# Attention of a fused transformer block: 24 of 32 maxima computed inside qkv, score banks paired from unit 9, and the turn of the outputs moved behind the next four units' last values

**Profile.** One profiled execution on the slowest core, in us unless ns is written; L12 is line 12 of the kernel. 1 busy time (PEld: TensorE's weight loads), 2 busy tenths in 40 slices (PEclk: granted clock), 3 DMA queues, 4 the chain that ended last, 5 costly groups with the idle time before them and its releaser, 6 DMA issues.

```text
span 398.4 us, 10250 instructions
## 1 busy us (share of the span) xinstructions
PE 373.5 (94%) x4035; PEld 243.4 (61%) x4035; DVE 262.6 (66%) x771; ACT 207.0 (52%) x436; POOL 133.1 (33%) x152
## 2 busy tenths in 40 slices
PE   8999999999988999999986888799999999999996
PEld 4665545556544777677654555577656666656675
DVE  2688885677688866664475354568897958475552
ACT  4356454443134788988884576656675243231200
POOL 6029999989543900002120000036300101001130
PEclk9999999999999999999998899999999999999999
DMA  5999200000000134441145120000000000000011
GB/s 167 289 336 267 90 2 3 2 18 2 2 0 16 30 50 72 63 61 33 41 47 51 14 29 2 2 2 2 2 1 2 30 16 17 29 17 29 16 46 45
DMA packets 44021, 19.34 MB, mean 49 GB/s; under 512 B 36605, under 2 KB 42337, under 8 KB 43848
## 3 DMA queue, kind: packets, MB, share of 16 engines
q1 hardware_dynamic: 43974, 18.69, 20.2%
HBM read 13.89 MB, written 4.73 MB: 47 GB/s over the span
## 4 chain that ended last, share of the span: by engine, by line
PE 72%; DVE 16%; ACT 7%; issue 4%; DVEq 0%; ACTq 0%
PE psum L1030 14%; PE psum L1046 13%; PE psum L600 7%; PE psum L901 6%; PE psum L955 4%; PE psum L706 2%; PE psum L860 2%; PE psum L969 2%; ACT stage L1170 2%; PE psum L1007 2%; DVE MX L1444 2%; PE psum L941 2%; PE psum L718 2%; DVE scratch L1414 2%; PE psum L662 2%
## 5 line engine op out<-in xcount | busy, mean ns | idle before, releaser
L1030 PE MATMUL psum<-scratch,W 128*128 128x512 f16 (+1 forms) x252 | 57.9, 379 | 0.0
L1046 PE MATMUL psum<-W,big 128*128 128x288 f16 x432 | 55.1, 286 | 0.0
L1266 ACT ACTIVATE big<-psum 128x512 f32<-128x512 f32 x36 | 21.3, 597 | 57.3 <-PE psum L1030 52.5
L901 PE MATMUL psum<-WQ,scratch 128*128 128x288 f16 (+1 forms) x336 | 49.1, 286 | 1.6 <-DVE scratch L1435 1.2
L1046 PEld LDWEIGHTS psum<-W,big 128*128 128x128 f16 x432 | 42.2, 98 | 12.9
L594 POOL TENSOR_TENSOR X<-X,scratch 128x288 f32<-128x288 f32 x16 | 13.5, 856 | 83.6 <-DVE big L1595 83.6
L1214 ACT ACTIVATE big<-psum 128x1024 f32<-128x1024 f32 x32 | 32.3, 1024 | 17.2 <-PE psum L941 17.2
L1030 PEld LDWEIGHTS psum<-scratch,W 128*128 128x128 f16 (+1 forms) x252 | 24.6, 98 | 25.6
L901 PEld LDWEIGHTS psum<-WQ,scratch 128*128 128x128 f16 (+1 forms) x336 | 31.0, 98 | 10.2 <-issue 2.5
L589 POOL TENSOR_TENSOR X<-X,big 128x288 f32<-128x288 f32 x16 | 13.0, 826 | 70.2 <-ACT big L1241 69.9
L600 PE MATMUL psum<-ident 128*32 128x192 f32 (+3 forms) x124 | 35.7, 372 | 0.0
(11 more groups left out here) (230 smaller groups left out, 770.7 us busy)
## 6 DMA issues: line engine op xcount, KB each, us to landing
X<-in_x_dram SPq DMA_DIRECT2D x4, 576.0 KB, 15.4
value_rows<-scratch SPq DMA_DIRECT2D x16, 144.0 KB, 2.4
out_dram<-big SPq DMA_DIRECT2D x16, 144.0 KB, 1.7
big<-in_L_cond_W_dram SPq DMA_DIRECT2D x1, 2268.0 KB
big<-in_L_cond_ada_w_dram SPq DMA_DIRECT2D x2, 864.0 KB, 18.0
big<-value_rows SPq DMA_DIRECT2D x48, 36.0 KB, 2.5
stage<-in_L_cond_fc_w_dram SPq DMA_DIRECT2D x1, 1296.0 KB, 18.1
big<-in_L_cond_fc_w_dram SPq DMA_DIRECT2D x1, 1152.0 KB
```

The source lines that it names most:

```text
L901: mm = pe.matmul(UB[gu % 2][:, 0:D], HT[0:r, n % 2, a_, P * a:P * a + P], WQ[0:r, w_, D * w:D * w + D], start=(p_ == 0), stop=(p_ == 6))
L1030: mm = pe.matmul(FB[idx % 3], W1[0:r, w_, P * m:P * m + P], HT[0:r, n % 2, a_, :], start=(p_ == 0), stop=(p_ == 6))
L1046: mm = pe.matmul(YB[t % 2][:, 0:D], g[:, a_, f, cols], W2[:, w_, f, :], start=(f == 0 and a_ + w_ == 0), stop=(f == NF - 1 and w_ == 1))
L1266: act.activation(G32[:, idx % 2, :], FB[idx % 3], ACT.Gelu, scale=1.0 / (FINE * FINE)).then_inc(gelu_sb, 1)
```

**Old kernel.**

| what | value |
|---|---|
| device time, median of 3 runs | 400.33 us (400.14 to 400.94) |
| the profiled execution: its time, its span | 400.57 us, 398.4 us |
| TensorE matmul busy | 373.5 us (94%) |
| VectorE busy, ScalarE busy | 262.6 us (66%), 207.0 us (52%) |
| L1214 exponential of a unit, 128x1024 | 32 times, 1024 ns each |
| L1444 maximum of a unit, VectorE | 32 times, 685 ns each |
| L849 maxima, TensorE | 512 matmuls, 10.5 us busy, 6.6 us idle before them, 6.3 us of it until VectorE L1444 |
| L955 values from PSUM block E | 384 matmuls, 17.4 us busy, 2.9 us idle before them, 1.7 us of it until VectorE L1544 |

**Reference program.**

```python
x = x + einsum('btd,nd->btn', z_rot - z, U)             # rotation in a basis U of P
ada = silu(c) @ ada_w + ada_b                            # shifts, scales, gates
x = x + gate_msa * attention(modulate(layernorm(x)))
x = x + gate_mlp * mlp(modulate(layernorm(x)))           # mlp: fc1, gelu, fc2

def attention(x):                                        # 16 heads of 18; n = 2, t = 1024
    qkv = (x @ qkv_w + qkv_b).reshape(n, t, 3, H, DH)
    q, k, v = qkv[:, :, 0], qkv[:, :, 1], qkv[:, :, 2]
    attn = softmax(einsum('nthd,ntkd->nthk', q * scale, k))   # heads against heads, token by token
    out = einsum('nthk,ntkd->nthd', attn, v)
    return out.transpose(0, 2, 1, 3).reshape(n, t, d) @ proj_w + proj_b
```

**Modification.** 24 of the 32 maxima are now made in qkv slots 21 to 46, in eight of every nine slots, where it was 16 in two of every three slots from 24. The remaining eight are made one to a unit in units 0 to 7. The constants that follow from it move: the last two groups of maxima are turned in step 7 instead of 11, and the scores alternate between the two pairs of banks from unit 9 instead of 13. The copies of the outputs are all on VectorE, where the first two were on ScalarE, and go to two pairs of SBUF buffers by turns, where there was one pair. The outputs of units 4w to 4w+3 are turned in step 4w+8, right after the values of unit 4w+7, instead of in step 4w+6; the last two turns stay in steps 30 and 34.

```diff
@@ -148,7 +148,7 @@
         VG = [v.rearrange("p (c g d) -> p c g d", c=2, g=16) for v in VGS]
         o += 2 * CH
 
-        OT = [scratch[:, o + a_ * 5 * CH // 2:o + a_ * 5 * CH // 2 + CH] for a_ in range(2)]
+        OT = [[scratch[:, o + a_ * 5 * CH // 2 + p_ * CH:o + a_ * 5 * CH // 2 + p_ * CH + CH] for a_ in range(2)] for p_ in range(2)]
         HT = scratch[:, o:o + 5 * CH].bitcast(F16).rearrange("p (a s n) -> p a s n", a=2, s=5)
         o += 5 * CH
         SV = scratch[:, o:o + 4 * D].rearrange("p (a d) -> p a d", a=4)
@@ -315,11 +315,11 @@
         JOB = {j: i for i, j in enumerate(jobs)}
         TAIL = [(2 * NCH - 1, k % 2, k // 2) for k in range(8)]
         assert len(jobs) % 2 == 0
-        AHEAD = {24 + 3 * s_ // 2: s_ for s_ in range(16)}
-        LATER = {st: 1 if st < 4 else 2 for st in range(10)}
-        ROWS_AFTER = 11
-        PAIRED = 12
-        DVE_AT = 9
+        AHEAD = {21 + 9 * s_ // 8: s_ for s_ in range(24)}
+        PAIRED = UNITS - len(AHEAD)
+        ROWS_AFTER = PAIRED - 1
+        DVE_AT = 4
+        TURNED = [4 * w + 8 for w in range(UNITS // 4 - 2)] + [UNITS - 2, UNITS + 2]
         GATE_AT = 1
         EXP_TABLE_AT = 2 * NQ + 1
         NSLOT = NQ * NCH + 1
@@ -331,7 +331,7 @@
 
         def later(st):
 
-            return [16 + sum(LATER.get(i, 0) for i in range(st)) + k for k in range(LATER.get(st, 0))]
+            return range(len(AHEAD) + st, min(len(AHEAD) + st + 1, UNITS))
         NORMS = [(0, TPC * n, TPC) for n in range(NCH)] + [(1, 0, TPC), (1, TPC, TPC), (1, 8, 8)]
         def lows(gu):
 
@@ -966,7 +966,7 @@
                 for c_ in range(2):
                     pe.wait_ge(ot_ready, 2 * w + c_ + 1)
                     for q in range(4):
-                        mm = pe.transpose(OB[c_][:, P * q:P * q + P], OT[c_][:, P * q:P * q + P], ident[:, :])
+                        mm = pe.transpose(OB[c_][:, P * q:P * q + P], OT[w % 2][c_][:, P * q:P * q + P], ident[:, :])
                     mm.then_inc(o_turned, 1)
 
             pe.wait_ge(cast_done, 3 * NCH)
@@ -987,8 +987,8 @@
                     pe.wait_ge(mx_used, UNITS)
                     for n in range(2, NCH):
                         max_turn(MXB[n - 2], n).then_inc(mr_psum, 1)
-                if st >= 4 and st % 4 == 2:
-                    turn_values(st // 4 - 1)
+                if st in TURNED:
+                    turn_values(TURNED.index(st))
 
 
             def project(n):
@@ -1213,13 +1213,6 @@
                     act.wait_ge(pv_ready, s_ - 1)
                 act.activation(E[:, s_ % 2, :, :], psum[:, 3:5, :] if s_ > PAIRED and s_ % 2 else psum[:, 0:2, :], ACT.Exp, scale=DH ** -0.5 / (QSCALE * QSCALE)).then_inc(exp_done, 1)
 
-            def values_out(w):
-                act.wait_ge(pv_ready, 4 * w + 4)
-                if w >= 1:
-                    act.wait_ge(o_turned, 2 * w)
-                for c_ in range(2):
-                    act.copy(by_row(OT[c_]), by_tile(PO[c_])).then_inc(ot_ready, 1)
-
             act.wait_ge(folded, 2 * B)
             for st in range(UNITS + 1):
                 if st < UNITS:
@@ -1230,9 +1223,6 @@
                     for n in range(2, NCH):
                         act.wait_ge(mr_psum, n - 1)
                         act.mul(MRT[:, n, :], MXB[n - 2][0:64, 0:P], 1.0 / MROW).then_inc(mr_ready, 1)
-                if st < DVE_AT:
-                    if st >= 4 and st % 4 == 0:
-                        values_out(st // 4 - 1)
 
             def product_out(t):
                 act.wait_ge(proj_ready, t + 1)
@@ -1539,9 +1529,10 @@
 
             def values_out(w):
                 dve.wait_ge(pv_ready, 4 * w + 4)
-                dve.wait_ge(o_turned, 2 * w)
+                if w >= 2:
+                    dve.wait_ge(o_turned, 2 * w - 2)
                 for c_ in range(2):
-                    dve.tensor_copy(by_row(OT[c_]), by_tile(PO[c_])).then_inc(ot_ready, 1)
+                    dve.tensor_copy(by_row(OT[w % 2][c_]), by_tile(PO[c_])).then_inc(ot_ready, 1)
 
             for st in range(UNITS + 3):
                 for s_ in later(st):
@@ -1550,8 +1541,8 @@
                     tail_out(2 * st + 1)
                 if st >= DVE_AT and st % 4 == 0:
                     values_out(st // 4 - 1)
-                if st >= 4 and st % 4 == 2:
-                    normalise(st // 4 - 1)
+                if st in TURNED:
+                    normalise(TURNED.index(st))
             dve.wait_ge(o_norm, UNITS // 2)
             def middle(t0, k):
                 for t in range(t0, t0 + k):
```

**Outcome.** The edit saved 1.5% of the run time.

The changed kernel is faster: the ratio of its times to those of the kernel before is 0.9848, with a 95% interval of 0.9813 to 0.9882. On 400.33 us that is about 394.2 us; the timings were 394.31 and 395.52 us. The profiled execution has a span of 392.1 us, where it was 398.4. Slower executions occur in this case, and their timings are left out: the two that were profiled (the maxima part alone, and half of the maximum) lose some 13 us in the first 40 us of the span, long before the stages of the change, so of these two only the later stages are compared.

The account below looks back on a forecast made before the run. The prediction saw the units held by waits for VectorE and the exponential, and qkv by TensorE, which hardly idles there. A 10.8 us gain less a 3.6 us price gave -7.2 us: 393.2 us, range 390.8 to 396.2.

Parts of the forecast that it names:

- Two maxima in a unit: Units 4 to 11: each second maximum waits 0.80 us for VectorE; with one maximum each, units 4 to 7 take 6.5 us.
- The turn covers the copy: Paired units: the 1.09 us turn behind the last values covers the copy; four units take 5.26 us instead of 5.86.
- Row of maxima just in time: Units 8 to 31, about 31.8 us: includes under 1 us for a row of maxima the DMA brings just in time.
- The price in qkv: Qkv: eight more maxima cost 0.25 us each in spacing and 0.2 us each in waiting, 3.6 us in all.
- The sum: Whole kernel: gain of 10.8 us in units 4 to 31 against 3.6 us in qkv, -7.2 us, so 393.2 us.

Follow-up runs that it names:

- the maxima part alone: Kernel before with only 24 maxima in qkv and scores in pairs from unit 9; copies, single buffer pair and turn as before: 398.57 us, single timing.
- half of the maximum: Changed kernel with VectorE's maximum reading 32 of the 64 columns of each head: 391.74, 391.84 and 394.60 us, ratio 0.9813.
- the turn part alone: Kernel before with two pairs of buffers and the turn behind the next four units' last values; 16 maxima in qkv: 397.59 us, ratio 0.9930.

**Why the prediction was right on the units and short on the price.**

**Main cause.** The kernel gets faster because the attention units from the scores of unit 4 to those of unit 31 take 37.96 instead of 49.08 us: TensorE no longer waits for a second maximum in each of units 4 to 9 (5.2 us of waits before, none after), its clock no longer falls there, and it no longer waits for the copy of the outputs in each group of four paired units. The qkv slots, which take over eight of the maxima, give back 4.68 us of that. With only the maxima moved, the units took 42.53 us and qkv its full price, 398.57 us in all (one timing). With only the turn moved, the units took 45.95 us, at no price, 397.59 us in all. The changed kernel with only the turn put back to its old place took 41.87 us in the units. So the 11.12 us are made of 6.55 us from the maxima, 0.66 us from the copies on VectorE and the second pair of buffers, which were not run separately, and 3.91 us from the place of the turn, 0.65 us in each of six groups. Some 2.65 us of the gain is no saving but TensorE's own work on eight maxima, which moved to qkv and is part of the price there.

**Two maxima in a unit (right on the maximum, without the clock).** The prediction put the loss of units 4 to 11 down to the second maximum of a unit waiting for VectorE, and to scores with one pair of banks waiting for the exponential. Of the 5.38 us that TensorE was idle there, 5.2 us were six waits for the maximum; for the exponential there was one wait of 0.2 us. After the change units 4 to 7 took 6.88 us, forecast 6.5; in them is a wait of 0.50 us for a cast of ScalarE, which the forecast did not have. The prediction did not price the clock. Before the change TensorE was busy for only 7.72 of the 12.1 us up to 216.3 us, and then its granted clock was 0.54 for 7.4 us, so mostly at the lower of its two levels, 1.2 GHz. With idle matmuls put into those waits of the kernel before, the clock stayed at 1.00 and units 4 to 11 took 18.98 instead of 20.99 us; units 8 to 10 took 6.53 instead of 8.92 us. So the clock is about 2.4 us of the gain, and not its main part. The Trainium skill, "TensorE: Matmul & The Clock Gate", section "Part 1: The HAM clock gate (the "warmup" mystery)", says that activity is what releases the full clock; this case agrees, since filling the waits kept it.

**The turn covers the copy (right, and sized right).** Forecast was 5.26 us for four paired units, with 0.6 us of the 0.9 us wait gained because the exponentials then set the pace; measured 5.21 instead of 5.86 us. With the turn alone put back to its old place, and both buffers kept, the group took 5.86 us again and the kernel 397.81 us. So it is the place that gains in these groups, and the buffers only permit it.

**Row of maxima just in time (right, but with less cost).** A DMA brings the row of maxima that the scores of unit 16 need. The prediction allowed under 1 us for its coming just in time; the changed kernel's trace has no wait. Together with the shorter groups this made units 8 to 31 take 31.08 us, not 31.8. The margin is thin: the row was issued 5.5 us before these scores in the kernel before, and 3.1 us in the changed one. In the run whose maximum read half of the scores, issuing the 24 transfers ahead of the row took 19.4 instead of 18.7 us, and the scores waited 1.67 us for it; whether the smaller maximum caused this is not shown.

**The price in qkv (too small).** Forecast was 3.6 us, from 0.25 us of TensorE for each of eight more maxima and a wait of 0.2 us each; measured 4.68 us. Two terms were too small. TensorE was busy for 2.65 us longer, 0.33 us for each more maximum: the 0.25 us is only the distance from a maximum to the next instruction, and leaves out that the one before it also takes longer, 0.95 instead of 0.87 us. That is 0.65 us of the 1.08 us missed. The other 0.43 us is waiting: TensorE was idle for 2.03 us longer, forecast 1.6. And it does not wait 0.2 us each time: its waits for the maximum went from 1.1 to 4.0 us, three of them alone make 2.4 (0.55, 0.46 and 1.41 us), and waits for ScalarE's casts, 0.9 us before, fell away. The three lie in slots where VectorE had norms to compute or a split (the part of a value that f16 leaves over) waiting for ScalarE; the 0.2 us was read in quiet slots. With a maximum that reads half of the scores and takes 0.42 instead of 0.68 us, TensorE's waits for it fell to 1.6 us and qkv by 2.37 us, and TensorE was idle there for 2.22 us, where it was 2.38 us before the change. So the waiting, a little under half of the price, is the maximum in VectorE's queue, and the rest is TensorE's own work. The longest wait comes from further off: ScalarE loads a table for 1.28 us, VectorE's next piece of work waits for ScalarE, and the maximum stands behind it. With the load moved to another slot, the wait of 1.41 us went and one of 1.37 us appeared behind the new place. The Trainium skill, "Perfetto Trace Analysis", section "Tensor Engine Instruction (MATMUL, LD_WEIGHTS)", calls VectorE's and ScalarE's queues strict FIFO; the maximum that starts only after the 1.95 us wait of the split ahead of it agrees.

**The sum.** -7.2 us was forecast, with 393.2 us; the measured ratio makes it -6.1 us. By the two profiled spans it is -6.3 us. The gain in the units was forecast as 10.8 and was 11.12; the price in qkv was 1.08 us above its forecast, 0.65 us of it TensorE's work and 0.43 us its waiting, and units 0 to 3 took 0.18 us more.

**What to carry to other kernels.**

When two engines hand one buffer back and forth, look for work that neither needs, and put it exactly where the first would wait: a turn of 1.09 us laid over a copy of 1.29 us gave 0.65 us in each group of four, while a second buffer without the new order gave nothing in these groups. Work moved into a stage that seems to have room costs twice: its own time on the engine that is nearly full, read as the distance between the neighbours with and without it, and the waits, which go by what stands around it in VectorE's queue and not by VectorE's busy share (62% in qkv after the change): look at the slots it goes to, one by one. And a transfer that was early before can become the next wait when the stage ahead of it gets shorter: here the lead of the row of maxima fell from 5.5 to 3.1 us.

**What was not expected of the hardware.**

The granted clock fell in the kernel before after 12.1 us in which TensorE was busy for 7.72 us in short pieces, with no wait longer than 1.2 us; it fell in the same units with the turn part alone, and in none of these units in the traces where the waits were filled or gone. With half of the maximum it fell once, right behind the wait of 1.67 us for the DMA: the next values took 1.08 us instead of 0.64. Two matmuls of 160 columns in each of the six waits made the kernel before faster, by a ratio of 0.9946 (0.9925 to 0.9967), although they compute nothing.
